# Adding the causal mask of key tile 0 with TensorE in the score banks instead of with VectorE

## What was changed

The scores of key tile 0 are left open in their banks, and a further bf16 product per bank adds the mask: on the first 128 columns an identity with a 128x128 mask, on all later columns one row of 128 key values (-1.0e10/8 for key 0, -1.0e30 for the others) with a row of ones. Maximum and exponentials then read the banks. The three new constants lie in `mask0`, a tile of an earlier stage, and GpSimd sets them before the attention.

```diff
-        first_key = sb("a1_first", [P, 1], F32, ctx_b)
+        later0, past_keys, all_queries = mask0[:, 0, 0:P], mask0[0:1, 1, 0:P], mask0[0:1, 2, :]
...
+            e.memset(all_queries, 1.0).then_inc(Z["set"], 1)
+            e.wait_ge(Z["set"], 8)
+            e.tensor_copy(later0, laterf[:, :]).then_inc(Z["set"], 1)
...
                         mm = e.matmul(score_bank(u)[:, h, 0:ws[h]], KT[h * D:(h + 1) * D, t, :], QT[h * D:(h + 1) * D, c:c + ws[h]],
-                                      start=True, stop=not diag, skip_group_check=True)
+                                      start=True, stop=not diag and j > 0, skip_group_check=True)
+                if j == 0:
+                    for h in range(2):
+                        own = P if s == 0 and h == 0 else 0
+                        if own:
+                            e.matmul(score_bank(u)[:, h, 0:own], ident_bf[:, :], later0, start=False, stop=True, skip_group_check=True)
+                        if ws[h]:
+                            mm = e.matmul(score_bank(u)[:, h, own:ws[h]], past_keys, all_queries[:, 0:ws[h] - own],
+                                          start=False, stop=True, skip_group_check=True)
...
-                src = p if j == 0 else region(score_bank(u), j, s)
+                src = region(score_bank(u), j, s)
...
-                if j == 0:
-                    if u >= R:
-                        e.wait_ge(Z["attended"], u - R + 1)
-                    p = region(prb[u % R], j, s)
-                    if s == 0:
-                        masked.mark(e.tensor_tensor(p[:, 0, 0:P], src[:, 0, 0:P], laterf[:, :], ALU.add))
-                        masked.mark(e.tensor_scalar(p[:, 0, P:BANK], src[:, 0, P:BANK], first_key[:, :], None, ALU.add))
-                        masked.link(e.tensor_scalar(p[:, 1, :], src[:, 1, :], first_key[:, :], None, ALU.add))
-                    else:
-                        masked.link(e.tensor_scalar(p, src, first_key[:, :], None, ALU.add))
-                    src = p
```

More of the change, by code:

```diff
@@ L2025, in build @@
         laterf = sb("a1_laterf", [P, P], F32, ctx_b)
-        first_key = sb("a1_first", [P, 1], F32, ctx_b)
+        later0, past_keys, all_queries = mask0[:, 0, 0:P], mask0[0:1, 1, 0:P], mask0[0:1, 2, :]
         ctx_b.close()
-        b_names = ("set turned xt_copied k_ready k_copied v_ready v_copied q_ready q_copied pad_set s_ready masked max_ready exp_ready "
+        b_names = ("set turned xt_copied k_ready k_copied v_ready v_copied q_ready q_copied pad_set s_ready max_ready exp_ready "
                    "min_ready f_ready dve sums_ready scaled attended o_copied o_turned o_added")
@@ L2075, in a1_gpsimd @@
             e.memset(never[:, :], MASKED).then_inc(Z["set"], 1)
-            e.memset(first_key[:, :], MASKED).then_inc(Z["set"], 1)
+            e.memset(past_keys, MASKED).then_inc(Z["set"], 1)
             e.wait_ge(Z["set"], 3)
-            e.memset(first_key[0:1, :], MASK_ALL).then_inc(Z["set"], 1)
+            e.memset(past_keys[:, 0:1], MASK_ALL).then_inc(Z["set"], 1)
             e.affine_select(out=laterf[:, :], in_=laterf[:, :], compare_op=ALU.is_gt, fill=MASKED, base=0,
@@ L2084, in a1_gpsimd @@
             e.memset(laterf[0:1, :], MASK_ALL).then_inc(Z["set"], 1)
+            e.memset(all_queries, 1.0).then_inc(Z["set"], 1)
+            e.wait_ge(Z["set"], 8)
+            e.tensor_copy(later0, laterf[:, :]).then_inc(Z["set"], 1)
+            e.wait_ge(Z["set"], 9)
             for i in range(B):
@@ L2198, in turn_out @@
                     mm.then_inc(Z["o_turned"], 1)
-            e.wait_ge(Z["set"], 7)
+            e.wait_ge(Z["set"], 9)
             e.wait_ge(Z["k_copied"], len(STEPS))
@@ L2316, in add_out @@
                         e.tensor_tensor(h, h, bank[4 + s][0:LAST, 0:D], ALU.add).then_inc(Z["o_added"], 1)
-            e.wait_ge(Z["set"], 7)
-            masked = Chain(e, Z["masked"])
             for u, (i, j, s) in enumerate(UNITS):
```

## The program it belongs to

```python
s = (jnp.einsum('bnd,bmd->bnm', q, k) - (1.0 - mask) * 10000000000.0) * scale   # mask = triu(ones, k=1)
s = jax.nn.softmax(s, axis=1)
return jnp.einsum('bnm,bmd->bnd', s, v)
```

## The kernel as it stood

| | |
|---|---|
| median of 3 runs | 1781.99 us (1778.42 to 1782.19) |
| profiled execution: time, span | 1780.95 us, 1779.1 us |
| TensorE matmul busy | 1513.1 us (85%) |
| VectorE busy | 1191.6 us (67%) |
| ScalarE busy | 1046.9 us (59%) |
| mean granted TensorE clock | 0.943 |
| scores (L2163) | 848 instructions, 213.1 us busy |
| weighted values (L2185) | 848 instructions, 184.3 us busy |
| maxima from the banks (L2337) | 204 instructions, 206.1 us busy |
| exponentials from the banks (L2250) | 204 instructions, 194.5 us busy |

### One profiled run, no edit

The page is one execution under the profiler, slowest core; times in us unless marked ns, Lnnn a source line. Parts: engine busy times, 40 slices in busy tenths (PEclk is TensorE's granted clock), DMA queues, the critical chain, the costliest instruction groups (busy, mean ns, idle before and its releaser), DMA issues. The chain is left out here.

```text
span 1779.1 us, 24785 instructions
## 1 busy us (share of the span) xinstructions
PE 1513.1 (85%) x8256; PEld 666.6 (37%) x8256; DVE 1191.6 (67%) x2555; ACT 1046.9 (59%) x1827; POOL 737.8 (41%) x771
## 2 busy tenths in 40 slices
PE   0999943888862999999999597998989889599998
PEld 0666632555541333333333252333333233333333
DVE  4455565788856577877877555666666666588885
ACT  0444435676651577777777424545655555588875
POOL 2666741537223555565566201211221112255655
PEclk9999976999995999999999798989999999799999
DMA  9544020000001755555555000000000000265665
GB/s 233 99 77 78 2 95 1 0 1 1 1 1 33 174 132 121 128 137 120 129 136 140 4 1 1 1 1 1 1 1 1 0 1 1 59 139 115 132 138 117
DMA packets 92179, 113.64 MB, mean 64 GB/s; under 512 B 42808, under 2 KB 48656, under 8 KB 90768
## 3 DMA queue, kind: packets, MB, share of 16 engines
q1 hardware_dynamic: 84664, 107.14, 27.5%
q10 hardware_dynamic: 3288, 4.80, 0.9%
q0 software_dynamic: 4096, 0.07, 0.2%
HBM read 92.92 MB, written 8.78 MB: 57 GB/s over the span
## 5 line engine op out<-in xcount | busy, mean ns | idle before, releaser
L1293 POOL TENSOR_TENSOR f_total<-f_total,f_term 128x512 f32<-128x512 f32 (+1 forms) x286 | 360.2, 1259 | 290.9 <-DVE f_term L1265 275.7
L1118 ACT ACTIVATE f_hid<-bank,bias 128x1024 f32<-128x1024 f32 (+1 forms) x312 | 326.1, 1075 | 87.8 <-PE bank L967 85.8
L967 PE MATMUL bank<-f_XT,f_w 64*128 64x512 f32 (+1 forms) x1248 | 313.2, 613 | 14.0 <-ACT f_hid L1118 14.0
L2337 DVE TENSOR_REDUCE a_nm<-bank 128x1 f32<-128x1024 f32 (+5 forms) x204 | 206.1, 1023 | 141.6 <-PE bank L2163 76.3
L2250 ACT ACTIVATE a_prb<-bank,a_nm 128x1024 f32<-128x1024 f32 (+5 forms) x204 | 194.5, 955 | 172.0 <-DVE a_nm L2337 171.2
L979 PE MATMUL bank<-f_hid,f_w 128*64 128x512 f32 (+1 forms) x1248 | 292.5, 590 | 0.2 <-DVE f_term L1265 0.2
L1265 DVE SCALAR_TENSOR_TENSOR f_term<-bank,bias,f_wb 128x512 f32<-128x512 f32 (+1 forms) x286 | 205.7, 725 | 110.3 <-PE bank L979 95.9
L2163 PE MATMUL bank<-a_QT,a_KT 64*128 64x512 f32 (+4 forms) x848 | 213.1, 576 | 40.9 <-ACT a_prb L2250 38.8
L2101 POOL TENSOR_SCALAR a_vs<-Y,a_fc,a_tot 128x64 f32<-128x64 f32 x192 | 72.6, 393 | 325.7 <-DVE a_tot L2303 319.5
L2185 PE MATMUL bank<-a_prb,a_vs 128*64 128x512 f32 (+4 forms) x848 | 184.3, 541 | 0.9 <-POOL a_vs L2101 0.9
L967 PEld LDWEIGHTS bank<-f_XT,f_w 64*128 64x128 f32 x1248 | 104.4, 187 | 159.4 <-ACT f_hid L1118 78.4
(11 more groups left out here) (288 smaller groups left out, 2121.5 us busy)
## 6 DMA issues: line engine op xcount, KB each, us to landing
f_wb<-f_gates_dram SPq DMA_DIRECT2D x156, 512.0 KB, 6.5
edge_cells_dram<-blank ACTq DMA_DIRECT2D x4, 1024.0 KB, 10.2
edge_cells<-edge_cells_dram SPq DMA_DIRECT2D x4, 1024.0 KB, 9.0
img_row<-img_col SPq DMA_DIRECT2D x4, 841.0 KB, 12.6
img_col<-img_col SPq DMA_DIRECT2D x4, 840.8 KB, 9.0
img_row<-img_col SPq DMA_DIRECT2D x4, 826.5 KB, 16.3
img_col<-in_x_dram SPq DMA_DIRECT2D x4, 784.0 KB, 8.2
out_dram<-H SPq DMA_DIRECT2D x9, 256.0 KB, 10.3
```

The lines of the kernel that those rows point to most:

```text
L967: mm = e.matmul(hidden_bank[n % 2][:, h, 0:w], w1[h * D:(h + 1) * D, x, :], XT[h * D:(h + 1) * D, s * BANK:s * BANK + w], start=True, stop ...
L1118: e.activation(hid[n % HR][:, :, 0:w], hidden_bank[n % 2][:, :, 0:w], func, bias=bcol(name + "_b1", x)).then_inc(S["act_done"], 1)
L1293: e.tensor_tensor(total[s % 2][:, 0:w], total[s % 2][:, 0:w], term[k % TR][:, 0:w], ALU.add).then_inc(S["summed"], 1)
L2337: e.tensor_reduce(nm[t % RT][:, s:s + 1], src, axes, ALU.max, negate=True).then_inc(Z["max_ready"], 1)
```

## A guess before measuring

The prediction took TensorE as the limit, except at key tile 0, where the masked loop makes it wait. 8.4 us from that loop plus 4 us from the clock make 12 us less: 1770 us, range 1762 to 1778.

## On the chip

New time over old: 0.9945, so faster.

The changed kernel takes 1768.81 us (median of 6 runs, 1766.92 to 1771.49) against 1778.21 us before (6 runs, 1774.48 to 1782.19): ratio 0.9945, 95% interval 0.9928 to 0.9962, so 9.4 us less. The profiled execution took 1767.5 us, with a span of 1765.4 us and a mean granted clock (the share of full speed that TensorE was given) of 0.947. Maxima and exponentials of key tile 0 now stand in the same groups as all others (220 instructions each, 204 before).

The account below looks back on a forecast made before the run.

Parts of the forecast that it names:

- What bounds the kernel there: At key tile 0 of each batch, TensorE waits for the exponentials two units before; VectorE's mask lengthens that loop.
- Two passes, 2.8 us, and 0.3 us of VectorE's queue: At tile 0, two VectorE mask adds, some 2.8 us, leave the loop; VectorE's shorter queue gives back some 0.3 us.
- Two products at 0.5 us each: At tile 0, TensorE's mask products add 0.5 us to each of the loop's two turns, 1.0 us together.
- 2.1 us per batch: Net gain from the shorter loop at key tile 0: about 2.1 us per batch, 8.4 us in four.
- It is kept: Tile 0's gain should last, because TensorE is the limit behind it and gets only a few microseconds of new work.
- 4 us from the clock: Behind tile 0 of batches 0 and 1, one of two half-clock stretches, about 5 us each, likely vanishes: minus 4 us.
- The other side: Clock falls anew, for instance behind batch 2 and twice in later stages: three 5 us stretches, 1789 us; slower, chance 0.03.

## Review

### Why the prediction was right, and where its terms were off

The forecast was 1770 us (1762 to 1778), 12 us less, with 0.88 for faster. Measured were 1768.81 us against 1778.21, and in a second set of runs 1769.26 against 1779.25: 9.4 and 10.0 us less. The main cause is the shorter loop at key tile 0, where two VectorE passes made way for two shorter steps of TensorE: 10.88, 10.59 and 10.89 us fell to 9.38 in each of batches 1 to 3. The second is TensorE's clock, which no longer falls behind two of the four tiles 0.

- **What bounds the kernel there: right for the kernel before.** At tile 0 TensorE waits for the exponentials of the unit two before, and VectorE's mask lay inside that loop. With TensorE's idle time filled with work that nobody reads, and the mask left on VectorE, tile 0 of batches 1 and 3 still took 10.89 us; with no mask on any engine it took 8.20. In the changed kernel it no longer holds for the first of the loop's two turns: TensorE is busy for 9.22 of 9.38 us, and the scores of part 2 follow TensorE's own work without a wait.
- **Two passes, 2.8 us, and 0.3 us of VectorE's queue: too large.** With TensorE's products in place or not, the passes cost 2.67 or 2.68 us of a tile 0 in batches 1 and 3, not 3.1. So no further gain of the queue shows there. In batch 2 they cost 2.75 us with the products and 3.12 without.
- **Two products at 0.5 us each: too small.** They add 1.17 to 1.18 us to tile 0 of batches 1 and 3, 0.59 us each. The price was taken as at most 0.39 us for one product of 512 columns, but 0.389 us is the median of the row that it came from, and 0.634 its maximum, and how far two products overlap was guessed. In the trace the two products of a part of 1024 columns take 0.60 us together. The Trainium skill, "TensorE: Matmul & The Clock Gate", section "Single matmul latency", has a single product take a fixed part and a part by columns, (398 + N)/2.4 ns at full clock. The trace agrees: the filling products of 384 columns took 326 ns in the median, where an estimate by that formula gives 326.
- **So 2.1 us per batch was mis-sized:** the net is 1.50, 1.21 and 1.51 us in batches 1 to 3. Batch 0 gained 2.75 us in the pair of profiles, but there the clock over tile 0 changed too, from 0.63 to 0.79; in a second profile of the changed kernel, with 0.52 there, its tile 0 took 12.11 us instead of 10.74, a gain of 1.38. The direct gain is therefore 5.6 to 7.0 us, not 8.4.
- **It is kept: right.** Behind batch 2, at full clock in both kernels, the time to the next tile 0 is 97.44 and 97.43 us.
- **4 us from the clock: the sum came near, by two misses that offset each other.** The prediction had one of two half-clock stretches vanish, at a price of about 5 us each. Behind batch 1 one did: the granted clock rose from 0.51 to 1.00 over 10 us, and the stretch to the next batch fell from 102.70 to 99.47 us, which is 3.23 us and not 5 (TensorE is busy for 9.80 of these 10 us at half clock and for 8.76 at full, so it is not the only limit there). Behind batch 0 it stayed near half (0.54). Behind batch 3, where the prediction had counted on nothing, it rose from 0.84 to 1.00, and the rest of the attention fell by 1.41 us. That is 4.6 us in two stretches. The kernel before with TensorE's idle time filled, and the mask untouched, shows the cause: it took 4.4 us less than before, with full clock behind batches 1 and 3 and 3.23 and 1.38 us less there. The Trainium skill, same page, section "HAM oscillation — how this bites in real kernels", describes idle waits that throw TensorE back to the slow clock, so that the next block of work starts cold. The trace shows such a cold start behind batch 1, though behind several short waits, the longest 1.77 us, and not one long wait as in that page's kernel.
- **The other side: did not happen.** Three new stretches of slow clock would have ended at 1789 us. Behind batches 1 to 3 the changed kernel has none in either of its two profiles, and the stages behind this attention take 263.5 us in it (1765.4 - 1501.9) and 263.3 before (1779.1 - 1515.8).

By these figures, 5.6 to 7.0 us from the loop and about 4.6 from the clock give 10.2 to 11.6 us, a little above the measured 9.4 and 10.0. The clock's share varies from run to run, because the kernel before does not always lose as much: its 23 runs took 1773.62 to 1782.37 us, with a mean granted clock of 0.947 in the fastest and 0.942 to 0.944 in all above 1778 us. Three of these runs had 0.946 or 0.947 and took 1774.55 us in the mean; the nine runs of the changed kernel with the same clocks, of both sets, took 1768.88. The 5.7 us between them are an estimate of what the shorter loop gives by itself, and fit the 5.6 to 7.0 us above. In which stretch the clock stayed up in those runs is not shown, since only single executions have traces.

The products' price is only in part explained: with no mask at all the kernel was 7.5 us faster than the changed one, more than two products in each of four batches at 0.59 us (4.7 us). Batch 2 takes some of the rest, where they cost 1.91 us (9.38 - 7.47); what is left stays open, and the runs without the mask spread from 1760.37 to 1766.35 us.

### What to carry to other kernels

Price a pass by the loop that it stands in: here 17.6 us less VectorE work were worth some 6 us of time, namely two passes less two products in each batch; the rest of the VectorE work did not lie on the path that decides the end. Then look at what sets the pace once the wait is gone: in the changed kernel TensorE waits for only 0.16 us of a tile 0 of 9.38 us, so a product moved to it costs time by its place in TensorE's own order, even where it is outside the loop. And look at the clock behind a wait before counting the wait alone: in the kernel before, waits of 3.22 us in batch 1's tile 0 (10.88 - 7.66) were paid a second time, with 3.23 us, in the slow products that followed.

### What the runs showed of the hardware that was not expected

Work that computes nothing made the kernel faster. In the kernel before with TensorE's idle time filled, fourteen products of 384 columns per tile 0 (326 ns in the median, 1.15 us for six) left tile 0 of these batches at 10.89 us and took 4.4 us off the whole, mainly because the clock behind batches 1 and 3 stayed at 1.00 instead of 0.51 and 0.84.

TensorE's busy time in tile 0 and the clock behind it go together, but not simply. In batch 1 it was busy 7.66 of 10.88 us in the kernel before (clock behind it 0.51), 9.51 of 12.05 us with the mask added on both engines (0.83), 10.15 of 10.89 us with the filling products (1.00), 9.22 of 9.38 us in the changed kernel (1.00) and 7.39 of 8.20 us with no mask (1.00). The windows of tile 0 of batch 1 in the kernel before and, below, in the changed kernel:

```profile
1176.05:1186.93 10.88, 7.66 (x30) 2.07 (x30) 8.64 (x14) 4.22 (x10) 1.50 (x4) 0.98 0.00 0
```

```profile
1171.02:1180.40 9.38, 9.22 (x38) 2.68 (x38) 4.09 (x7) 4.07 (x9) 1.51 (x4) 1.00 0.00 0
```

Yet behind batch 2 the clock was at full in the kernel before, though TensorE was busy for only 7.31 of 10.59 us and waited there too (1.38, 1.32 and 0.59 us ahead of three scores). And the mask products with one row of weights, 20 of 28 with 512 columns, took 0.374 us in the median, hardly less than the 0.389 us (at least 0.379) of another stage's with 128 rows and 512 columns.
